# Products without a reader on TensorE, in the last selections and the first chunks of the causal stage

**Profile.** The page is one execution under the profiler, slowest core; times in us unless marked ns, Lnnn a source line. Parts: engine busy times, 40 slices in busy tenths (PEclk is TensorE's granted clock), DMA queues, the critical chain, the costliest instruction groups (busy, mean ns, idle before and its releaser), DMA issues. The chain is left out here.

```text
span 937.7 us, 20139 instructions
## 1 busy us (share of the span) xinstructions
PE 829.4 (88%) x7836; PEld 451.7 (48%) x7836; DVE 683.3 (73%) x1404; ACT 573.5 (61%) x1245; POOL 314.4 (34%) x231
## 2 busy tenths in 40 slices
PE   5868898999899999999865799999798699999897
PEld 2334333333333333343345456677655257667655
DVE  6768899989999999995036577776653687776543
ACT  5653474888488888888921376776422277767422
POOL 5320000000000000000016589887241798787131
PEclk9966797999799999999977899999999799999999
DMA  5000000000000000000070011111200011111001
GB/s 182 1 1 2 1 2 1 2 1 2 2 2 1 1 2 2 2 1 4 1 252 1 12 35 37 24 36 36 97 1 0 12 35 34 26 36 36 8 12 34
DMA packets 16947, 22.99 MB, mean 25 GB/s; under 512 B 2731, under 2 KB 10325, under 8 KB 16597
## 3 DMA queue, kind: packets, MB, share of 16 engines
q1 hardware_dynamic: 16852, 21.70, 8.2%
HBM read 12.26 MB, written 1.05 MB: 14 GB/s over the span
## 5 line engine op out<-in xcount | busy, mean ns | idle before, releaser
L678 DVE TENSOR_REDUCE max_part<-ps 128x1 f32<-128x512 f32 (+3 forms) x640 | 342.9, 604 | 26.2 <-PE ps L539 12.6
L634 ACT ACTIVATE probs<-ps 128x512 f32<-128x512 f32 (+3 forms) x640 | 289.4, 550 | 66.1 <-PE ps L571 38.2
L555 PE MATMUL ps<-k_stack,q_stack 48*128 48x512 bf16 (+3 forms) x640 | 166.7, 376 | 5.4 <-ACT probs L634 2.0
L571 PE MATMUL ps<-q_stack,k_stack 50*128 50x512 bf16 (+3 forms) x640 | 165.4, 367 | 6.2 <-DMA q_stack<-max_rows 2.9
L586 PE MATMUL ps<-probs,v_rows 128*32 128x512 f32 (+3 forms) x1280 | 155.3, 558 | 2.6 <-ACT early L640 1.6
L661 POOL CAST max_high<-max_neg 128x16 bf16<-128x16 f32 x16 | 3.1, 196 | 368.3 <-DVE max_neg L685 368.3
L1378 POOL TENSOR_TENSOR norms_l<-norms_l,minus_half 128x16 f32<-128x16 f32 x32 | 93.2, 2912 | 29.1 <-DVE norms_l L1456 28.1
L555 PEld LDWEIGHTS ps<-k_stack,q_stack 48*128 48x128 bf16 x640 | 48.9, 98 | 91.9 <-DVE max_part L678 42.5
L571 PEld LDWEIGHTS ps<-q_stack,k_stack 50*128 50x128 bf16 x640 | 47.7, 95 | 89.4 <-DVE max_part L678 39.3
L1372 POOL TENSOR_TENSOR early<-early 128x1024 f32<-128x1024 f32 x32 | 75.4, 2357 | 39.8 <-DVE early L1433 39.8
L1446 DVE TENSOR_TENSOR early<-ps,xpos_tab 128x1024 f32<-128x1024 f32 x32 | 39.2, 1225 | 64.2 <-ACT early L1270 64.2
(11 more groups left out here) (120 smaller groups left out, 1377.1 us busy)
## 6 DMA issues: line engine op xcount, KB each, us to landing
v_shifted<-v_l SPq DMA_DIRECT2D x62, 130.0 KB, 2.4
early<-in_rope SPq DMA_DIRECT2D x4, 512.0 KB, 7.4
xpos_tab<-in_xpos SPq DMA_DIRECT2D x2, 1024.0 KB, 6.6
wqkv<-in_wqkv SPq DMA_DIRECT2D x2, 768.0 KB, 7.5
xpos_tab<-in_xpos SPq DMA_DIRECT2D x2, 768.0 KB, 9.6
x_rows<-in_x SPq DMA_DIRECT2D x4, 256.0 KB, 3.6
q_stack<-max_rows SPq DMA_DIRECT2D x64, 2.0 KB
out<-x_rows SPq DMA_DIRECT2D x4, 256.0 KB, 2.3
```

The lines of the kernel that those rows point to most:

```text
L555: mm = pe.matmul(dst, qs[own(par), pair, t // TPB, t % TPB * P:(t % TPB + 1) * P], ks[own(par), pair, c, 0:keys], start=True, stop=not diag)
L571: mm = pe.matmul(dst, ks[own_with_max(par), pair, kt // TPB, kt % TPB * P:(kt % TPB + 1) * P], qs[own_with_max(par), pair, q, off:BLK], st ...
L634: act.activation(probs[:, s % DEPTH, j // 2, par, 0:BLK - off], ps[:, plan.slot_bank[plan.score_slot[s][j]], 0:BLK - off], ACT.Exp, scale= ...
L678: dve.tensor_reduce(mpart[:, t % 2, 2 * par + pair % 2, c:c + 1], ps[:, plan.unit_bank[n], 0:width(n)], X_AXIS, ALU.max).then_inc(s_smr, 1)
```

**Timings so far.**

- time before, median of 3: 941.9 us (938.62 to 945.14)
- the profiled execution: 939.54 us, span 937.7 us
- TensorE (PE) busy over the span: 829.4 us (88%)
- VectorE (DVE) busy: 683.3 us (73%)
- ScalarE (ACT) busy: 573.5 us (61%)
- granted TensorE clock, mean of the span: 0.933 of full speed

**Reference program.**

```python
def _L0_attn_ref(x, Wq, Wk, Wv, Wo):          # x: (1, 2048, 128), H = 16, Dh = 8
    q = (x @ Wq.T).reshape(B, S, H, Dh)
    k = (x @ Wk.T).reshape(B, S, H, Dh)
    v = (x @ Wv.T).reshape(B, S, H, Dh)
    q, k = _rope(q, k)
    scores = jnp.einsum('bqhd,bkhd->bhqk', q, k) / np.sqrt(Dh)
    scores = jnp.where(causal, -jnp.inf, scores)
    attn = jax.nn.softmax(scores, axis=-1)
    out = jnp.einsum('bhqk,bkhd->bqhd', attn, v).reshape(B, S, H * Dh)
    return out @ Wo.T

x = x + _L0_attn_ref(_layernorm(x), ...)
x = x + _L0_ffn_ref(_layernorm(x), ...)        # two layers, window 64, 8 heads of width 64
```

**Change tried.**

`select` gets, for the last three of its eight calls (n >= 5), three matmuls of 256 columns into bank 0 (XB) before each pair of selections, and a wait for the last copy out of that bank. In the causal stage, `Plan.lay` counts, for the first 64 us of its own clock, how long TensorE would wait ahead of each unit, score and turn; it divides that by 0.13 us. So many matmuls of 256 columns and 128 rows go into bank 6 (SPARE) ahead of that item. Nothing reads them. In the same 64 us the plan gives bank 6 to no unit and no score, so six banks are left. The first score of all gets none.

```diff
--- before.py
+++ after.py
@@ -60,6 +60,7 @@
 BANKS, UNIT, SLOT, DEPTH = 7, 0, 1, 3
 MOST_UNITS, MOST_SCORES, VALUES_SLACK, PREFER_UNITS = 4, 5, 1.4, 0.5
 TURN_LAG, ROWS_LAG, FILLED, FREED = 1.2, 3.5, 0.2, 0.15
+SPARE, SPARE_UNTIL, FILL = 6, 64.0, 0.13
 
 
 class Plan:
@@ -76,6 +77,7 @@
         self.values_after_unit, self.values_after_scores = {}, {}
         self.par, self.score_slot, self.scores_done = ([[] for s in self.steps] for i in range(3))
         self.turn_slot = []
+        self.fill_unit, self.fill_scores, self.fill_turn = {}, {}, {}
         self.unit_bank, self.slot_bank, self.unit_prior, self.slot_prior = [], [], [], []
         self.lay()
 
@@ -94,7 +96,11 @@
 
         def bank():
 
-            return min(free, key=lambda b: free[b][0])
+            return min((b for b in free if b != SPARE or pe > SPARE_UNTIL), key=lambda b: free[b][0])
+
+        def fills(begin):
+
+            return max(0, round((begin - max(pe, *rows)) / FILL)) if pe <= SPARE_UNTIL else 0
 
         def take(banks, priors):
 
@@ -136,6 +142,7 @@
                                                        or min(unit_at, score_at) > first + 0.25)
             unit_now = unit_at <= first + 0.1 and (score_at > first + 0.1 or free_vector <= free_scalar + PREFER_UNITS)
             if turn_at <= first + 0.1:
+                self.fill_turn[turn] = fills(turn_at)
                 if self.units_before[s][j]:
                     self.turn_after_unit[n - 1] = turn
                 else:
@@ -148,6 +155,7 @@
                 free[b] = (slot_end[-1], (SLOT, len(slot_end)))
             elif unit_now and not values_now:
                 par = last = units[n][4]
+                self.fill_unit[n] = fills(unit_at)
                 pe = stream(unit_at, par, share_of(units[n]), units[n][3] == units[n][1] // TPB)
                 taken = 0.065 + 0.533 * share_of(units[n])
                 if n and units[n][1] != units[n - 1][1]:
@@ -169,6 +177,7 @@
             else:
                 off = max(0, kt - TPB * CHUNKS[k][0]) / TPB
                 last = par
+                self.fill_scores[s, j] = fills(score_at)
                 pe = stream(score_at, par, 1 - off, kt >= TPB * CHUNKS[k][0])
                 scored[par] += 1
                 self.par[s].append(par)
@@ -476,7 +485,13 @@
 
                 pe.wait_ge(s_low, n + 1)
                 pe.wait_ge(s_select, 32)
+                if n >= 2 * NB - 3:
+                    pe.wait_ge(s_xtc, NB)
                 for j in range(PAIRS * n, PAIRS * (n + 1), 2):
+                    if n >= 2 * NB - 3:
+                        for i in range(3):
+                            pe.matmul(ps[:, XB, 0:2 * P], sel[:, 0, 0, 0, :], part[:, n // 2 % 2, n % 2, 0, 0:2 * P],
+                                      start=True, stop=True)
                     for jj in (j, j + 1):
                         if jj >= RING4:
                             pe.wait_ge(*stacked(jj - RING4))
@@ -545,12 +560,18 @@
                     reader, count = prior
                     pe.wait_ge(s_smr if reader == UNIT else s_e, count)
 
+            def stream_spare(times):
+
+                for i in range(times):
+                    pe.matmul(ps[:, SPARE, 0:2 * P], identb[:, 0, :], ks[:, 0, 0, 0:2 * P], start=True, stop=True)
+
             def max_scores(n):
 
                 k, t, pair, c, par = units[n]
                 keys = width(n)
                 diag = c == t // TPB
                 dst = ps[:, plan.unit_bank[n], 0:keys]
+                stream_spare(plan.fill_unit[n])
                 bank_free(plan.unit_prior[n])
                 mm = pe.matmul(dst, qs[own(par), pair, t // TPB, t % TPB * P:(t % TPB + 1) * P],
                                ks[own(par), pair, c, 0:keys], start=True, stop=not diag)
@@ -567,6 +588,8 @@
                 diag = kt >= TPB * q
                 slot = plan.score_slot[s][j]
                 dst = ps[:, plan.slot_bank[slot], 0:BLK - off]
+                if (s, j) != (0, 0):
+                    stream_spare(plan.fill_scores[s, j])
                 bank_free(plan.slot_prior[slot])
                 mm = pe.matmul(dst, ks[own_with_max(par), pair, kt // TPB, kt % TPB * P:(kt % TPB + 1) * P],
                                qs[own_with_max(par), pair, q, off:BLK], start=True, stop=not diag)
@@ -590,6 +613,7 @@
 
             def turn_max(k):
                 slot = plan.turn_slot[k]
+                stream_spare(plan.fill_turn[k])
                 pe.wait_ge(s_two, 3 * (k + 1))
                 bank_free(plan.slot_prior[slot])
                 for j in range(TPB):
```

**Predicted.** PE seemed the limit in the two slow causal stretches, with VectorE busy 83%. Gains of 2 us (full clock there) and 1 us (selections), minus 0.5 us, gave 2.5 us less: 939.4 us, between 932 and 946.5.

**After the run.** The kernel now needs 1.6% more time.

The kernel became slower: 955.4 us, median of 4 runs (952.18 to 963.7), against 940.9 us for the kernel before in 4 runs (938.62 to 945.14). The ratio is 1.0163, with a 95% interval of 1.0082 to 1.0244. The profiled execution took 958.4 us, with a span of 956.6 us.

The account below looks back on a forecast made before the run.

Parts of the forecast that it names:

- 2 us less by a full clock in the causal stage: Causal stage, 76 to 89 and 107.2 to 120 us: full clock gains 1.1 to 3.0 us, say 2, read from VectorE.
- 0.5 us back: Half a microsecond lost again to the sixth bank alone and to spare products that outlast their wait.
- The term of the selections: Last selections: six spare products ahead of each batch, batches behind faster or hiding them; together about 1 us less.
- The rival that was named: Selections and causal stage: clock stays down, batches slower, spare products some 0.21 us delay units 3 us; 948 us, no own chance.

**Why the prediction was wrong.**

The kernel was forecast at 939.4 us, between 932 and 946.5, with a chance of 0.08 for slower by over 1%; it took 955.4 us, against 940.9 us for the kernel before. The forecast was 2.5 us less: 1 us less in the last three selections (24 products each, on 32 rows), 2 us less by a full clock in the causal stage, and 0.5 us back.

**The term of the selections failed, and this is the main cause.** The prediction had six spare products stand ahead of each batch of twelve selections, with the twelve as fast as before, and came to about 1 us less. The change puts three ahead of each pair of selections. A batch of twelve owes its time to four products that run side by side in four strips of 32 rows; twelve took 0.84 us at full clock. A product on all 128 rows between the pairs leaves two side by side, and six then take as long as twelve did. A selection of 24 products, with its spare products on top, is then PE's own sum, 4 x (0.75 + 1.40) = 8.6 us at half clock, where the whole took 4.5 us before, with waits in it. In the trace of the changed kernel the three selections took 27.0 us instead of 17.2, 9.8 us more. With this part of the change alone the kernel took 950.3 us, 9.8 us more than before, and its trace showed 9.6 us in the selections and nothing in the causal stage. With the same products all ahead of the four strips it took 941.9 us, within the noise of the kernel before. With one product of eight columns between the pairs it took 946.3 us.

So the step that failed is the placement: that the spare products stand ahead of the whole batch and leave its overlap whole. The diff shows three of them inside the loop over pairs, and `select` chooses the 32 rows by the pair's number. With the placement that the prediction had in mind, the trace shows 0.3 us less in the selections, not 1 us: the first selection took 0.8 us more, and the two behind it gained 0.5 us each, not 0.7 us.

**The clock did not rise in the selections.** The prediction's gain there counted on it. It was 0.50 from 60.5 to 80.3 us in the changed kernel. Of the 8.6 us a selection took, the half clock is nearly half: at full clock, the first of the three with the same products took four times (0.43 + 0.75) us, 4.7 us. I estimate from this that at full clock the three would have lost about 2 us to the kernel before, not 9.6. The large loss needs both, the parted strips and the half clock.

**In the causal stage the clock rose, and the stage still took 1.4 us more instead of 1.5 us less.** The prediction saw two slow stretches, at 76 to 89 and 107 to 120 us, and expected 2 us from a full clock there, less 0.5 us. The clock was 1.00 from the first turn of the row maxima on. The stage is taken in pieces from one turn of maxima to the next. The piece from the second to the third turn became 2.0 us shorter (20.2 to 18.3 us), but it had mostly been at full clock before (0.87). The piece ahead of it, at 0.50 before, became 0.3 us longer, and the one behind it, at 0.66 before, 0.4 us longer. So a single piece shows the 2 us, and the agreement with the forecast is luck; from the first to the fourth turn the gain was 1.2 us. Why it came in that piece, no run shows.

The piece up to the first turn became 2.1 us longer. It has 23 spare products in it, the first five of them at half clock. The plan counted 23 x 0.13 = 3.0 us for them; from each start to the next product's start they took 4.3 us, and VectorE sat idle 2.5 us there instead of 0.5. This is the other term that was mis-sized: 0.5 us was set aside for spare products that outlast their wait, together with the sixth bank. The bank costs nothing: with it withheld and no spare products the kernel took 940.7 us and the stage 418.9 us, as before.

**The rival that was named had a right mechanism and too small a size.** It said that spare products, planned at 0.13 us, last some 0.21 us if the clock stays down, and priced the kernel at 948 us. With the causal stage's part alone and no spare products before the first turn, the clock did stay at 0.50 from there to the second turn, units (the scores whose maxima VectorE takes) with a spare product between them stood 1.08 us apart instead of 0.65, and the kernel took 948.8 us, 9.2 us above the kernel before. A spare product alone between two units lasted 0.33 us at half clock, and it parted units that had run side by side, two in 0.64 us: this overlap the prediction left whole too. In the changed kernel itself the clock rose in the stage, so this was not what happened there. For the selections the rival gave 3.2 us, where 9.8 us were lost.

**What is open.** The causal stage's part alone is 4.2 us slower by the medians (2.2 to 6.5 us by the interval), where its one trace shows 1.3 us in the stage. Parts of the program that no kernel changed differ between single traces by 3 us (before the last selections) and 5 us (the local layers; 454.4 us in the kernel with the bank withheld and no spare products, which is no slower), and one trace each can't say whether the missing 2.9 us lie there. Whether the order of the products kept the clock up in the selections with the products ahead of the strips, or it was chance, isn't shown either: it is one trace, and it has only 0.3 us less in the selections and 1.3 us less in the causal stage, with no gain in the median.

**What to carry to other kernels.**

Before putting anything into TensorE's stream, ask which products run side by side there: a product on all rows between products on strips ends the overlap, even if it has eight columns; in front of the group it can be nearly free. Two products on halves of the rows lose their overlap in the same way. Filler has a price in time, which depends on the clock granted when it runs and on whether it stands alone (0.21 us for one of 256 columns, 0.43 us for three in a row, at full clock). So size it for the lower clock, or expect PE to become the limit where the clock doesn't come. And look first at what limits a stretch at half clock: here VectorE was busy 83% of it, so two stretches of 26 us in all held, by the prediction's estimate, only 1 to 3 us to be won, and the pieces that cover them won 1.2 us.

**What the runs showed of the hardware.**

A busy TensorE did not mean a full clock. With the causal stage's spare products alone, and none of them before the first turn, PE was busy 13.90 of 13.90 us and then 4.80 of 4.80 us, and the granted clock was 0.50 in both. In the selections of the kernel after, PE was busy more than before (23.0 us of 27.0, instead of 10.6 of 17.2) at about the same mean clock (0.63 and 0.64). With the selections' spare products alone, ahead of the four strips, PE was busy 12.4 of 16.8 us there and the clock was 1.00.

The Trainium skill, "TensorE: Matmul & The Clock Gate", What's actually happening, puts it as "the default state is throttled, and activity releases the throttle". The clock did rise within the first chunk in the kernel after, which agrees; the 18.7 us at 0.50 with PE busy throughout do not follow from busy time as this profile counts it, and here the measurement decides.

Products on different 32-row strips ran side by side although the program gives them as one pair's six products and then the other pair's six: four started together at 51.64 us. The order in the program did not part them; a full-row product did. Two units on the two halves of the rows ran side by side as well, 0.64 us for both at half clock, and a full-row product parted these too.
